# The next batch's first convolution placed among the routing steps, and queries and keys of the first attention from one projection

### What is the reference?

```python
def conv_same(x, w, b): ...             # 3x3, stride 1, NHWC
def layer0(x):                          # B, H, W, C = 4, 64, 64, 128; DQK, DV = 4, 16
    c1 = conv_same(jax.nn.elu(x), W1, b1)
    a, b = jnp.split(conv_same(c1, W2, b2), 2, axis=-1)
    f = (a * jax.nn.sigmoid(b)).reshape(B, H * W, C)
    q, k, v = f @ Wq + bq, f @ Wk + bk, f @ Wv + bv
    # softmax over earlier positions only, scale 1/4, one head repeated eight times, then W3
    ...
    return x + c3
t = layer0(x).reshape(B, 4096, 128)
t = t + attention(layernorm(t))         # 4 heads of 32, full softmax over 4096 tokens
xh = layernorm(t)
probs = softmax(xh @ router_w + router_b)          # 8 experts
top_p, top_i = top_k(probs, 2); top_p /= sum(top_p)
t = t + sum_k top_p[k] * (xh @ expert_w[top_i[k]] + expert_b[top_i[k]])
```

### What was edited?

The input transposes, the ELU and the first convolution leave the head of the loop. For batch 0 they stand before the loop; for each later batch they stand in the body of the batch before, between its second normalisation and its gates, in a fixed order on each engine. The loop runs three times, and the last batch is written out behind it without a next one. The ELU's scratch moves from `work` to `c3`, and its PSUM banks to 5 and 6, the convolution's to 4 and 7, the gates' to 2 and 3. The router products of block j follow four blocks after its transpose instead of directly.

The second part: the weights of queries and keys lie in one matrix of 64 columns (queries from column 0, keys from 32), so that one product and one masked copy on ScalarE give both; the values go to a bank of their own, and waits are changed to suit.

```diff
@@ -165,8 +165,20 @@
     return 2 if j == 1 else 4
 
 
-def query_key_banks(j):
-    return (0, 1) if j < 2 else (5, 4)
+def query_key_bank(j):
+    return 0 if j < 2 else 5
+
+
+def value_bank(j):
+    return 1 if j < 2 else 4
+
+
+def x_bank(j):
+    return 5 + j % 2
+
+
+def sum_bank1(j):
+    return (4, 7)[j % 2]
 
 
...
         b2h = sb("b2h", [P, 1])
-        wq0 = sb("wq0", [P, 16])
-        wk0 = sb("wk0", [P, 16])
+        bqk0 = sb("bqk0", [64, 1])
+        bqk0m = sb("bqk0m", [64, 1])
...
+            with pool.Fori(0, B - 1) as b:
+                batch(b, True)
+            batch(B - 1, False)
...
+            def elu_exp(n, j):
+                act.wait_ge(s_min, n * J + j + 1)
+                act.activation(c3[:, 2 + j % 2, :], c3[:, j % 2, :], ACT.Exp).then_inc(s_eexp, 1)
+
+            def keep_conv1(n, j):
+                act.wait_ge(s_conv1, n * J + j + 1)
+                if j == 0:
+                    act.wait_ge(s_border, n * 7 + 2)
+                act.activation(inner(c1, j), rows(ps[:, sum_bank1(j), :]), ACT.Identity,
+                               bias=b1[:, 0:1]).then_inc(s_c1, 1)
...
+            for j in range(3):
+                elu_exp(0, j)
+            for j in range(J):
+                keep_conv1(0, j)
+                if j + 3 < J:
+                    elu_exp(0, j + 3)
-            with act.Fori(0, B) as b:
+            def batch(b, more):
...
-                    for s, bank in enumerate(query_key_banks(j)):
-                        last = act.activation(work[0:16, 2 + s, :].bitcast(F32R), ps[0:16, bank, :], ACT.Identity,
-                                              bias=bqk0m[:, s:s + 1], scale=con[0:16, C_MASK + s:C_MASK + s + 1])
-                    last.then_inc(s_hm0, 1)
+                    act.activation(work[0:64, 2, :].bitcast(F32R), ps[0:64, query_key_bank(j), :], ACT.Identity,
+                                   bias=bqk0m[:, 0:1], scale=con[0:64, C_MASK:C_MASK + 1]).then_inc(s_hm0, 1)
...
@@ -675,15 +695,36 @@
                     chunk(c)
                 keep_acc1(LAST)
                 act.wait_ge(s_t1, b * J + J)
+                def router_exp():
+                    act.wait_ge(s_rexpi, b + 1)
+                    act.sem_inc(s_none, 1)
+                    act.activation(work[:, 0, 0:T * E], work[:, 0, 0:T * E], ACT.Exp).then_inc(s_rexp, 1)
+
                 deviations(1)
-                for j in range(J):
+                keep_normalised(1, 0)
+                keep_normalised(1, 1)
+                if more:
+                    elu_exp(b + 1, 0)
+                    elu_exp(b + 1, 1)
+                keep_normalised(1, 2)
+                keep_normalised(1, 3)
+                if more:
+                    keep_conv1(b + 1, 0)
+                    elu_exp(b + 1, 2)
+                for j in range(4, J):
                     keep_normalised(1, j)
-                act.wait_ge(s_rexpi, b + 1)
-                act.sem_inc(s_none, 1)
-                act.activation(work[:, 0, 0:T * E], work[:, 0, 0:T * E], ACT.Exp).then_inc(s_rexp, 1)
+                if more:
+                    keep_conv1(b + 1, 1)
+                    elu_exp(b + 1, 3)
+                router_exp()
+                if more:
+                    for j in range(2, J):
+                        keep_conv1(b + 1, j)
+                        if j + 2 < J:
+                            elu_exp(b + 1, j + 2)
                 act.wait_ge(s_gT, b + 1)
-                act.activation(work[:, 1, :], ps[:, 3, :], ACT.Copy)
-                act.activation(psum4[:, 0, :], ps[:, 4, :], ACT.Copy).then_inc(s_gTs, 1)
+                act.activation(work[:, 1, :], ps[:, 2, :], ACT.Copy)
+                act.activation(psum4[:, 0, :], ps[:, 3, :], ACT.Copy).then_inc(s_gTs, 1)
 
                 act.wait_ge(s_gTs, b + 1)
                 for t in range(T):
...
+
+            def elu_min(n, j):
+                dve.wait_ge(s_xT, n * J + j + 1)
+                dve.tensor_scalar(c3[:, j % 2, :], ps[:, x_bank(j), :], 0.0, None, ALU.min).then_inc(s_min, 1)
+
+            def elu(n, j):
+                if j == 0:
+                    dve.wait_ge(s_border, n * 7 + 1)
+                dve.wait_ge(s_eexp, n * J + j + 1)
+                dve.scalar_tensor_tensor(inner(c0, j), rows(c3[:, 2 + j % 2, :]), -1.0,
+                                         rows(ps[:, x_bank(j), :]), ALU.add, ALU.max).then_inc(s_elu, 1)
...
-                    for s, (dst, bank) in enumerate(zip((q0, k0), query_key_banks(j))):
-                        last = dve.scalar_tensor_tensor(dst[0:16, j, :], ps[0:16, bank, :], bqk0[:, s:s + 1],
-                                                        work[0:16, 2 + s, :], ALU.add, ALU.subtract)
+                    for at, dst in ((0, q0), (32, k0)):
+                        last = dve.scalar_tensor_tensor(dst[0:16, j, :], ps[at:at + 16, query_key_bank(j), :],
+                                                        bqk0[at:at + 16, 0:1], work[at:at + 16, 2, :],
+                                                        ALU.add, ALU.subtract)
...
-                                      ps[:, 7, 0:CT * DV].rearrange("p (t d) -> p t d", d=DV),
+                                      ps[:, value_bank(j), 0:CT * DV].rearrange("p (t d) -> p t d", d=DV),
...
@@ -1007,9 +1058,30 @@
                 for i in range(T):
                     last = dve.bn_aggr(mv[:, i, :], stats[:, i, :])
                 step(last, vb)
+                def next_min(j):
+                    if more:
+                        elu_min(b + 1, j)
+
+                def next_elu(j):
+                    if more:
+                        elu(b + 1, j)
+
                 norm(1)
-                for j in range(J):
-                    normalise(1, j)
+                normalise(1, 0)
+                normalise(1, 1)
+                next_min(0)
+                next_min(1)
+                next_elu(0)
+                next_elu(1)
+                normalise(1, 2)
+                normalise(1, 3)
+                next_min(2)
+                normalise(1, 4)
+                normalise(1, 5)
+                next_elu(2)
+                normalise(1, 6)
+                normalise(1, 7)
+                next_min(3)
 
                 dve.wait_ge(s_rl, b + 1)
                 wide = [P, T, E]
@@ -1027,6 +1099,7 @@
                                        rb[:, :].unsqueeze(1).broadcast_to(wide), ALU.add), vb)
                 step(dve.tensor_reduce(col[:, :, 0], logit, AX_X, ALU.max), vb)
                 dve.tensor_tensor(logit, logit, over(0), ALU.subtract).then_inc(s_rexpi, 1)
+                next_elu(3)
                 dve.memset(psum4[:, 1:3, :], 0.0)
                 dve.wait_ge(s_rexp, b + 1)
                 step(dve.tensor_reduce(col[:, :, 0], logit, AX_X, ALU.add), vb)
@@ -1034,10 +1107,13 @@
                 step(dve.tensor_tensor(pr, logit, over(0), ALU.mult), vb)
                 for r in range(2):
 
+                    next_min(4 + 2 * r)
                     step(dve.tensor_reduce(col[:, :, 1 + r], pr, AX_X, ALU.max), vb)
                     step(dve.tensor_tensor(cand, pr, over(1 + r), ALU.is_equal), vb)
+                    next_elu(4 + 2 * r)
                     step(dve.tensor_tensor(cand, cand, desc, ALU.mult), vb)
                     step(dve.tensor_reduce(col[:, :, 3], cand, AX_X, ALU.max), vb)
+                    next_min(5 + 2 * r)
                     step(dve.tensor_tensor(cand, cand, over(3), ALU.is_equal), vb)
 
                     if r == 0:
...
@@ -1046,6 +1122,7 @@
                     else:
                         step(dve.tensor_tensor(cand, cand, pr, ALU.mult), vb)
                         step(dve.tensor_tensor(sel, sel, cand, ALU.add), vb)
+                    next_elu(5 + 2 * r)
                 step(dve.tensor_tensor(col[:, :, 0], col[:, :, 1], col[:, :, 2], ALU.add), vb)
                 step(dve.reciprocal(col[:, :, 0], col[:, :, 0]), vb)
                 dve.tensor_tensor(gates[:, :, 0:E], sel, over(0), ALU.mult).then_inc(s_g, 1)
...
@@ -1105,50 +1186,48 @@
...
+            def x_to_channels(n, j):
+                if j % 2 == 0:
+                    pe.wait_ge(s_x[j // 2], n * 16 + 16)
+                if j >= 2:
+                    pe.wait_ge(s_elu, n * J + j - 1)
+                for i in range(CT):
+                    last = nc.tensor.transpose(ps[:, x_bank(j), P * i:P * i + P], xin[:, CT * j + i, :], ident)
+                last.then_inc(s_xT, 1)
+
+            def conv1(n, j):
+                pe.wait_ge(s_elu, n * J + min(j + 2, J))
+                if j == 0:
+                    pe.wait_ge(s_border, n * 7 + 2)
+                    pe.wait_ge(s_cw[0], n * 16 + 16)
+                if j >= 2:
+                    pe.wait_ge(s_c1, n * J + j - 1)
+                for k in range(9):
+                    last = mm(ps[:, sum_bank1(j), :], w1[:, k, :], inner(c0, j, k // 3, k % 3),
+                              start=(k == 0), stop=(k == 8))
+                last.then_inc(s_conv1, 1)
+
```

(129 more changed lines are left out.)

1 line of the change is left out of this document (removed).

### What does the profiler show before the change?

The page is one execution under the profiler, slowest core; times in us unless marked ns, Lnnn a source line. Parts: engine busy times, 40 slices in busy tenths (PEclk is TensorE's granted clock), DMA queues, the critical chain, the costliest instruction groups (busy, mean ns, idle before and its releaser), DMA issues.

```text
span 4705.4 us, 64558 instructions
## 1 busy us (share of the span) xinstructions
PE 4252.1 (90%) x20768; PEld 1966.1 (42%) x20768; DVE 3271.1 (70%) x3958; ACT 2658.3 (56%) x3296; POOL 373.3 (8%) x283
## 2 busy tenths in 40 slices
PE   6997999997899799999789979999978997999987
PEld 3443444444344344444434434444343443444434
DVE  1365899996136589999614658999961465999996
ACT  1124788883112478888311338888731134888873
POOL 1002000002100200000310020000030002000003
PEclk9999999997999999999799999999979998999997
DMA  1002100001000200000100020000010002000000
GB/s 49 0 1 45 23 15 15 8 8 45 8 0 1 50 18 15 14 8 8 47 5 1 1 61 13 9 14 8 9 49 3 1 1 61 15 8 15 10 6 19
DMA packets 75803, 80.63 MB, mean 17 GB/s; under 512 B 12688, under 2 KB 56880, under 8 KB 75440
## 3 DMA queue, kind: packets, MB, share of 16 engines
q1 hardware_dynamic: 75440, 76.07, 6.8%
HBM read 17.30 MB, written 8.39 MB: 5 GB/s over the span
## 4 chain that ended last, share of the span: by engine, by line
PE 82%; DVE 7%; issue 4%; SPq 3%; ACT 3%; POOL 0%; DMA 0%; ACTq 0%; DVEq 0%; POOLq 0%
PE ps L1358 22%; PE ps L1368 21%; PE ps L1164 11%; PE ps L1132 6%; PE ps L1501 5%; PE ps L1225 3%; PE ps L1190 3%; PE ps L1378 2%; PE ps L1212 2%; SPq L440 2%; ACT prob L667 1%; DVE work L858 1%; DVE mx L779 1%; PE ps L1478 1%; PE ps L1308 1%
## 5 line engine op out<-in xcount | busy, mean ns | idle before, releaser
L667 ACT ACTIVATE prob<-ps 128x1024 f32<-128x1024 f32 x2048 | 1943.5, 1032 | 376.6 <-PE ps L1358 370.0
L986 DVE TENSOR_TENSOR psums<-psums,prob 128x2048 f32<-128x2048 f32 x704 | 1605.5, 2281 | 18.4 <-ACT prob L667 1.3
L1358 PE MATMUL ps<-qst,kst 97*128 97x512 f32 x4096 | 1201.9, 423 | 25.5 <-DMA qst<-hi 19.5
L1358 PEld LDWEIGHTS ps<-qst,kst 97*128 97x128 f32 x4096 | 705.5, 189 | 795.2 <-ACT prob L667 635.8
L1368 PE MATMUL ps<-prob,v 128*32 128x512 f32 x8192 | 1020.5, 600 | 10.2 <-issue 6.8
L605 ACT ACTIVATE prob<-ps 128x1024 f32<-128x1024 f32 x288 | 289.1, 1024 | 500.3 <-PE ps L1212 499.4
L1164 PE MATMUL ps<-c,w 128*128 128x512 f32 x1152 | 555.3, 601 | 5.5 <-DVE k L753 5.5
L982 DVE TENSOR_TENSOR psums<-prob 128x2048 f32<-128x2048 f32 x160 | 366.4, 2290 | 184.3 <-ACT prob L667 184.3
L779 DVE TENSOR_REDUCE mx<-ps 128x1 f32<-128x512 f32 x448 | 302.5, 690 | 163.4 <-PE ps L1190 161.5
L1368 PEld LDWEIGHTS ps<-prob,v 128*32 128x32 f32 x8192 | 197.7, 108 | 467.7 <-issue 353.6
L1190 PE MATMUL ps<-k,q 128*128 128x512 f32 (+2 forms) x576 | 343.5, 612 | 31.7 <-DVE mx L779 20.0
(11 more groups left out here) (153 smaller groups left out, 3183.5 us busy)
## 6 DMA issues: line engine op xcount, KB each, us to landing
kst<-prob SPq DMA_DIRECT2D x192, 128.0 KB, 2.4
qst<-hi SPq DMA_DIRECT2D x256, 64.0 KB, 2.0
prob<-in_x SPq DMA_DIRECT2D x16, 512.0 KB, 6.1
qst<-lo SPq DMA_DIRECT2D x128, 64.0 KB, 2.0
out<-work SPq DMA_DIRECT2D x32, 256.0 KB, 2.3
w<-in_L_conv_W SPq DMA_DIRECT2D x4, 1152.0 KB, 9.1
w<-in_L_conv_W SPq DMA_DIRECT2D x4, 576.0 KB, 7.6
ew<-in_L_ffn_expert_w SPq DMA_DIRECT2D x1, 512.0 KB
```

Of the source, the lines that this page charges most:

```text
L667: act.activation(prob[:, kt % RING, 2 * h2:2 * h2 + 2, :], ps[:, bank:bank + 2, :], ACT.Exp, scale=float(P) ** -0.5).then_inc(s_e1, 1)
L986: dve.tensor_tensor(group, group, prob[:, kt % RING, :, :], ALU.add).then_inc(s_sum, 1)
L1358: last = mm(ps[:, bank + i, :], kst[0:97, h, P * kt:P * kt + P], qst[0:97, c % 2, h, :], start=True, stop=True)
```

### What were the times without the change?

| | before |
|---|---|
| median of three runs | 4704.62 us (4701.38 to 4705.0) |
| profiled execution, its own time | 4707.16 us |
| span of the profiled execution | 4705.4 us |
| TensorE busy | 4252.1 us, 90% |
| VectorE busy | 3271.1 us, 70% |
| ScalarE busy | 2658.3 us, 56% |
| GpSimd busy | 373.3 us, 8% |
| mean granted TensorE clock | 0.952 |

### What did the forecast say?

TensorE, mostly by being awaited, was taken to bound the stretch. Per boundary 64 + 16 + 17 + 4 + 11 + 3 = 115 us, 36 us less over three; with 28 us from the projection, 4640 us, range 4595 to 4685.

### Faster or slower?

Change in run time: -1.3%.

The changed kernel takes 4645.01 us (median of four runs, 4639.26 to 4648.67) where the kernel before, run beside it, takes 4703.0 us: 58 us less, a ratio of 0.9874 with a 95% interval of 0.9862 to 0.9886. The time lies 5 us from the one forecast. The split behind it is far off: of the two parts, the one that was forecast to give less gave nearly all, and that the total came out so close is luck.

A forecast was written before the change was run, and what follows sets the result against it.

The forecast's parts named there:

- 36 us for the second: Three batch boundaries, experts left out: moving the first convolution was to bring 126.9 us to 115 us, 12 us less each.
- the projection's saving is its product, with the copy off the path: Attention: one projection removes a 9.8 us TensorE product per batch, copy counting only in first rows; 7 us per batch, 28 us.
- eight convolutions at the boundary take 7.99 us each: Batch boundary, routing stretches: the eight moved convolutions take 7.99 us each, 64 us, and cover the routing arithmetic.
- seven waits for the ELU cost 17 us, 2.5 us each: Batch boundary: each next convolution waits for input transposed only after the previous one, seven waits of 2.5 us, 17 us.
- transposes and router products take 16 us warm: Batch boundary, routing: transposes and router products, on a warmer clock, take some 16 us instead of 20.
- the forecast of 4 and 11: Batch boundary: gate transposes and copies add 4 us; draining the output at the hand-over stays, about 11 us.
- the second convolution starts cold, for 3 us: After the hand-over: the second convolution starts on a cold clock, costing 3 us by estimate.
- The danger that was named: Boundary: VectorE's order makes waits 5 us, two convolutions at half clock; 33 us more each, about 4740 us; slower: chance 0.07.

### Why the total was right and its parts were not

The main cause of the measured 58 us is the projection: put alone into the kernel of before it takes 51 us off (4652.24 against 4703.08 us), while moving the first convolution, and writing out the last batch, takes off 8.5 us alone (4694.64 us). The prediction had 28 us for the first and 36 us for the second, and came within 5 us of the time by luck: the two errors have opposite signs.

**That the projection's saving is its product, with the copy off the path.** The step failed by what it left out. The product was sized well: issued twice, with all else as in the kernel with the projection alone, it costs 29.5 us or a little less, against the 28 us that were forecast for the whole projection. What was missed is a wait of TensorE behind it. In the kernel before, the values and the transposes back to tokens shared a PSUM bank, so in four rows of every batch (a row is one block of 512 tokens) those transposes stood still for 1.21 us until ScalarE's two copies and VectorE's splits were done; the change gives the values another bank and drops the wait. With the projection alone those rows became 2.1 us shorter at a full clock, 0.85 us of product and 1.2 us of idle time. With the copy doubled and the wait put back, the time rises by 41.6 us and TensorE stands ahead of those transposes again, mostly 1.44 us each and 21.1 us in all. The rest of the rise is other idle time of TensorE in the first attention, 7 us, and 8.4 us of longer busy time with the same products; two of four rows looked at had a mean granted clock of 0.95 and 0.97 where they had 1.00 before. The idle time could have been read before the change: the trace by line puts 19.5 us of TensorE's idle time ahead of those transposes (14.5 and 5.0 us).

**That eight convolutions at the boundary take 7.99 us each.** Wrong: at the first boundary they took 73.2 us and not 64, because five of them ran in part at the lower clock (9.7 to 10.3 us each). The 7.99 us were read where the convolutions waited 1.38 us each and the clock was 1.00. Of the moved ones, the first two come behind transposes and router products at the lower clock (0.50 and 0.54 in the stretches of 9 and 10 us ahead of and into them), and five stand behind waits of 2.3 to 2.8 us; in stretches around three of these waits, those of 2.63, 2.75 and 2.76 us, the granted clock was 0.51. The Trainium skill, page "TensorE: Matmul & The Clock Gate", section "What's actually happening", states that the throttled clock is the default state and that activity releases it. This trace agrees, with 0.51 around the wait of 2.63 us and 1.00 over 40.5 us where, with the transposes placed earlier, the convolutions do not wait. Not every such wait brought it: with the move alone, the seventh convolution stood behind 2.76 us and still took 7.99 us.

**That seven waits for the ELU cost 17 us, 2.5 us each.** The size of one was right, the number was not: five convolutions waited for an ELU, 2.63, 2.29, 2.75, 2.29 and 2.76 us, 12.7 us. Two waits of another kind, of transposes for the normalised tokens, 3.34 and 1.81 us, bring the sum to 17.9 us, so that this term, too, came out near by luck. The waits are longer than the 1.38 us of before because the moved transposes run only two blocks ahead of the convolutions and not three. With the input transposed one convolution earlier, four of the five waits go, the three boundaries lose 42.9 us in sum, and the time falls to 4599.34 us. The waits and the clock behind them are where the gain of the move went.

**That transposes and router products take 16 us warm.** They did take 16.1 us (20.1 us before), but the input's own transposes, 5.5 us, which moved along with the convolution, were left out of the sum. The gates took 4.0 us and the drain of the output 10 us, near the forecast of 4 and 11. In all, the stretch without the experts came to 125 us, where the terms ahead of the second convolution's slow start add up to 112 against 127 us before. So a boundary became 3.5 to 7 us shorter, the warmer expert stage included, and not 15 us.

**That the second convolution starts cold, for 3 us.** Right in kind and near in size: its first 72 instructions take 33.1 us instead of 31.1 us. But the loss is larger than that: with the move alone the first attention, four batches together, is 18.4 us longer in one profiled execution, 13.9 us of it longer busy time of TensorE with the same products. That eats what the boundaries gain there, 14.7 us. Batch 0, which has no hand-over, is 5 us longer too, so the cold start is not the whole cause, and the rest stays open.

**What was not seen at all.** Writing out the last batch also spares GpSimd's clearing of tiles for a batch that never comes, and with it some 6 us ahead of the last routing. VectorE's first step there takes 0.18 us instead of 5.2 us, and with the clearing put back it takes 5.18 us again.

The danger that was named, waits of 5 us and convolutions at half clock throughout, did not come: at the first boundary the waits stayed below 3.4 us, and five of eight convolutions ran in part at the lower clock, none throughout.

### What carries over to other kernels?

A product that is moved into the gaps of another engine's work must be priced at the clock and with the waits of its new place: keep the lead that the work feeding it had before, and issue that work ahead of the current product (46 us here for an exchange of order on two engines). When two results share a PSUM bank, look at which engine waits for the other's reader; giving one its own bank can be worth nearly as much as the arithmetic that is saved (19.5 us of idle time here, beside some 28 us for the product). And a right total does not show a right reason: only the two parts run apart showed which one had paid.

### What did the runs show of the hardware?

A VectorE step of 32 elements per partition took 5.18 us while GpSimd cleared large tiles, and 0.18 us without. The Trainium skill, page "SBUF — State Buffer", section "Who interferes with whom", states that VectorE and GpSimd share a port pair, that a `tensor_scalar` can enter a mode that takes it, and that whichever comes first keeps the other out for the whole instruction. The trace agrees in that the step ends only after GpSimd's large clearings, though it stood through two of them, of 3.6 and 3.5 us, and not one; in which mode the step ran, no run shows.

A product of 64 output columns took TensorE about as long as one of 16 (10.2 us per batch against 9.8 us), and a copy of 64 partitions about as long on ScalarE as one of 16 (774 against 763 ns).
